# Graph and expert layers: kept rows stored as rounded part and remainder, the first edge sum in fp32r, four consecutive rows a partition in the first stage

### Which function is being tuned?

```python
def _L0_gnn_ref(feat, W_self, W_neigh, src, dst):
    h_self = feat @ W_self
    h_neigh = feat @ W_neigh
    h_sparse = _maxk(h_neigh, 32)      # the 32 largest of each row stay, the others become 0
    msg = h_sparse[src]
    summed = segment_sum(msg, dst, num_segments=n)
    deg = segment_sum(ones, dst, num_segments=n)
    return h_self + summed / maximum(deg, 1.0)[:, None]

x = x + _L0_gnn_ref(_layernorm(x), ...)
x = x + _L0_ffn_ref(_layernorm(x)[None], ...)[0]        # 8 experts of two layers and an output, mixed by a softmax gate
x = x + _L1_gnn_ref(_layernorm(x), edge_weight, ...)    # second edge sum, batch norm
x = x + _L1_ffn_ref(_layernorm(x)[None], ...)[0]        # 8 experts, each row goes to one
```

### Which lines change?

Each kept row is stored as 512 floats: the remainder (256) and the part rounded to fp32r (256). ScalarE makes the rounded part with a copy, GpSimd the remainder with a subtraction, two groups late, into a buffer of two halves that is stored three groups late. The gather brings 2 KB a row in place of 1 KB, and TensorE multiplies the selection matrix (now fp32r, its values 0 and 1) by the rounded part with the ones (258 columns) and then by the remainder (256 columns), instead of one fp32 matmul of 257 columns. In the first stage a partition holds four consecutive rows in place of rows 125 apart, so each of its transfers is one contiguous piece per partition, and each is split into partitions 0 to 111 and 112 to 124. In the second stage, the normalized rows of the layer and of the next one share the buffer of the edge sums, the first stage's rows are loaded straight into `acc`, and the transposed rows share the buffer `b_h2_full`; waits keep these uses apart.

```diff
         M = {
-            "kept": dram("kept_rows", (nodes, D)),
+            "kept": dram("kept_rows", (nodes, 2 * D)),
...
-        h = sb("a_h", [SUB, 2, PER, 2 * D])
+        h = sb("a_h", [SUB, 2, 2, PER, D])
...
         kept = sb("a_kept", [SUB, PER, D])
+        parts = sb("a_kept_parts", [SUB, 2, PER, 2, D], F32R)
...
+        PARTS = ((0, 112), (112, SUB))
+        LANDED = 16 * len(PARTS)
+
+        def rows_of(dram, g):
+
+            at = g * GRP
+            return dram[slice(at, at + GRP) if isinstance(g, int) else bass.ds(at, GRP), :].rearrange("(p j) d -> p (j d)", j=PER)
+
+        def of_group(buffer, g):
+
+            n = g % 2
+            if len(buffer.shape) == 4:
+                return buffer[:, n, :, :] if isinstance(g, int) else buffer[:, bass.ds(n, 1), :, :].rearrange("p a j d -> p (a j) d")
+            return buffer[:, n, :, :, :] if isinstance(g, int) else buffer[:, bass.ds(n, 1), :, :, :].rearrange("p a s j d -> p (a s) j d")
...
-                for j in range(PER):
-                    sp.dma_start(x[:, 0, j, :], A["x"][j * SUB:(j + 1) * SUB, :]).then_inc(x_first[j], 16)
+                def whole(buffer, low, high):
+                    return buffer[low:high].rearrange("p j d -> p (j d)")
+
+                for low, high in PARTS:
+                    sp.dma_start(whole(x[:, 0, :, :], low, high), rows_of(A["x"], 0)[low:high]).then_inc(x_first, 16)
...
                 def zero_sums(g):
-                    rows = M["sum0"][bass.ds(g * GRP, GRP) if not isinstance(g, int) else slice(g * GRP, g * GRP + GRP), :]
-                    sp.dma_start(rows.rearrange("(p j) c -> p (j c)", j=PER), zeros[0:SUB, 0:PER * (D + 1)]).then_inc(zeroed, 16)
+                    for low, high in PARTS:
+                        sp.dma_start(rows_of(M["sum0"], g)[low:high], zeros[low:high, 0:PER * (D + 1)]).then_inc(zeroed, 16)
...
-                    apart(sp, x_in, (g - 1) * 16, S["started"])
+                    apart(sp, x_in, (g - 1) * LANDED, S["started"])
                     apart(sp, hp_done, (g - (XRING - 1)) * PER, S["started"])
-                    sp.dma_start(half(x, g), rows_of(A["x"], g)).then_inc(x_in, 16)
+                    for low, high in PARTS:
+                        sp.dma_start(whole(half(x, g), low, high), rows_of(A["x"], g)[low:high]).then_inc(x_in, 16)
...
                     apart(sp, h_done, g * PER + 2 * PER, S["started"])
-                    apart(sp, xs_out, g * 16, S["started"])
-                    sp.dma_start(rows_of(M["xs"], g), half(h, g)[:, :, 0:D]).then_inc(xs_out, 16)
-
-                def store_kept(g, n):
-
-                    apart(sp, kept_out[n], g * 16, S["started"])
-                    apart(sp, kept_done, g * PER + (2 * n + 2), S["started"])
-                    sp.dma_start(rows_of(M["kept"], g, 2 * n, 2), kept[:, 2 * n:2 * n + 2, :]).then_inc(kept_out[n], 16)
+                    apart(sp, xs_out, g * LANDED, S["started"])
+                    for low, high in PARTS:
+                        sp.dma_start(rows_of(M["xs"], g)[low:high], whole(of_group(h, g)[:, 0, :, :], low, high)).then_inc(xs_out, 16)
+
+                def store_kept(g):
+
+                    apart(sp, kept_out, g * LANDED + LANDED, S["started"])
+                    apart(sp, low_done, g + 1, S["started"])
+                    for low, high in PARTS:
+                        sp.dma_start(rows_of(M["kept"], g)[low:high], of_group(parts, g)[low:high].bitcast(F32).rearrange("p j n d -> p (j n d)")).then_inc(kept_out, 16)
 
                 def group(g, m, more=True):
                     if more:
                         load_x(g + 2)
                     if m is not None:
                         load_raw(g + 1, m)
+                    zero_sums(g)
                     store_xs(g - 1)
-                    if not isinstance(g, int) or g > 1:
-                        store_kept(g - 2, 1)
-                    zero_sums(g)
-                    store_kept(g - 1, 0)
+                    if not isinstance(g, int) or g >= 3:
+                        store_kept(g - 3)
...
+                    nc.scalar.activation(of_group(h, g)[:, :, j, :], hp[j][0:SUB, :].rearrange("p (s d) -> p s d", s=2), ACT.Copy).then_inc(h_done, 1)
+
+                def high_part(g):
+
+                    act.wait_ge(kept_done, g * PER + PER)
+                    apart(act, kept_out, g * LANDED, S["started"])
+                    nc.scalar.activation(of_group(parts, g)[:, :, 1, :], kept[:, :, :], ACT.Copy).then_inc(high_done, 1)
...
                             nc.scalar.activation(piece_of(W[names[m]][0], expert_of(g, m)), half(raw, g), ACT.Copy).then_inc(first_done, 1)
+                            if not isinstance(g, int):
+                                high_part(g - 2)
...
-                    apart(pool, kept_out[j // 2], g * 16, S["started"])
-                    nc.gpsimd.tensor_tensor(kept[:, j, :], mask[:, :], slot_of(h, g, j)[:, D:2 * D], ALU.mult).then_inc(kept_done, 1)
+                    if j == 0 and (not isinstance(g, int) or g > 0):
+                        apart(pool, low_done, g, S["started"])
+                    nc.gpsimd.tensor_tensor(kept[:, j, :], mask[:, :], of_group(h, g)[:, 1, j, :], ALU.mult).then_inc(kept_done, 1)
...
+                def low_part(g):
+
+                    pool.wait_ge(high_done, g + 1)
+                    nc.gpsimd.tensor_tensor(of_group(parts, g)[:, :, 0, :], kept[:, :, :], of_group(parts, g)[:, :, 1, :], ALU.subtract).then_inc(low_done, 1)
 
                 def group(g, m):
+                    if not isinstance(g, int):
+                        low_part(g - 2)
...
             for j in range(half * h, half * (h + 1)):
-                nc.gpsimd.indirect_dma_start(out=rows[:, r % 2, j, 0:D], out_offset=None, in_=table,
+                nc.gpsimd.indirect_dma_start(out=rows[:, r % 2, j, 0:2 * D].bitcast(F32), out_offset=None, in_=table,
...
-            nc.tensor.matmul(bank, sel[:, j, :], block[:, j, :], start=j == 0, stop=j == CH - 1).then_inc(rows_used, 1)
+            nc.tensor.matmul(bank, sel[:, j, :], block[:, j, D:], start=j == 0, stop=False)
+            nc.tensor.matmul(bank[:, 0:D], sel[:, j, :], block[:, j, 0:D], start=False, stop=j == CH - 1).then_inc(rows_used, 1)
...
-        rows = sb("b_rows", [128, 2, CH, D + 1])
+        rows = sb("b_rows", [128, 2, CH, 2 * D + 2], F32R)
+        ones = sb("b_ones", [128, 2])
         at_base = sb("b_at_base", [128, WIN])
-        sel = sb("b_sel", [128, CH, WIN])
+        sel = sb("b_sel", [128, CH, WIN], F32R)
...
-        sums = sb("b_sums", [SUB, PER, D + 1])
-        xs = sb("b_xs", [SUB, PER, D])
+        sums = sb("b_sums_or_normed", [SUB, PER, D + 1])
         deg = sb("b_deg", [SUB, 2, PER])
...
-        xn = sb("b_xn", [SUB, PER, D])
-        xnT = sb("b_xnT", [128, KD, GRP])
+        xn = sums[:, :, 0:D]
...
+        xnT = h_full[1]
...
+        xl = xn
...
-                    apart(sp, acc_done, g * PER + PER, S["started"])
+                    if not isinstance(g, int) or g > 0:
+                        apart(sp, xnT_ps_done, g * KD, S["started"])
+                        apart(sp, xl_out, g * 16 - 16, S["started"])
+                        apart(sp, x2_out, g * 16 - 16, S["started"])
                     sp.dma_start(sums[:, :, :], group_rows(M["sum0"], g)).then_inc(sums_in, 16)
-                    sp.dma_start(xs[:, :, :], group_rows(M["xs"], g)).then_inc(sums_in, 16)
+                    sp.dma_start(half(acc, g), group_rows(M["xs"], g)).then_inc(sums_in, 16)
...
+                        if k == 0:
+
+                            act.wait_ge(rest_done, g * (2 * KD * E0) + 2 * KD)
...
+                                if e == 0 and layer == 1:
+                                    act.wait_ge(logit_ps_done, g + 1)
+                                    act.wait_ge(x_rest_done, g * KD + KD)
...
-                    if not isinstance(g, int) or g > 1:
-
-                        dve.wait_ge(x2_out, g * 16 - 16)
                     for j in range(PER):
-                        nc.vector.scalar_tensor_tensor(out=slot_of(acc, g, j), in0=sums[:, j, 0:D], scalar=deg[:, 1, j:j + 1], in1=xs[:, j, :],
+                        nc.vector.scalar_tensor_tensor(out=slot_of(acc, g, j), in0=sums[:, j, 0:D], scalar=deg[:, 1, j:j + 1], in1=slot_of(acc, g, j),
...
+                        dve.wait_ge(xnT_ps_done, min(g + 2, G) * KD if isinstance(g, int) else g * KD + 2 * KD)
```

More of the change, by code:

```diff
@@ L241, in first_linear @@
         hp = [pb(f"a_hp{j}", [128, 512]) for j in range(PER)]
-        x_first = [sem(f"a_x_first{j}") for j in range(PER)]
+        x_first = sem("a_x_first")
         x_in = sem("a_x_in")
@@ L260, in first_linear @@
         kept_done = sem("a_kept_done")
-        kept_out = [sem(f"a_kept_out{n}") for n in range(PER // 2)]
+        kept_out = sem("a_kept_out")
+        high_done = sem("a_kept_high_done")
+        low_done = sem("a_kept_low_done")
         xs_out = sem("a_xs_out")
@@ L285, in expert_of @@
```

(74 more changed lines are left out.)

### What did one profiled run look like?

The page is one execution under the profiler, slowest core; times in us unless marked ns, Lnnn a source line. Parts: engine busy times, 40 slices in busy tenths (PEclk is TensorE's granted clock), DMA queues, the critical chain, the costliest instruction groups (busy, mean ns, idle before and its releaser), DMA issues. The chain is left out here.

```text
span 6425.3 us, 113540 instructions
## 1 busy us (share of the span) xinstructions
PE 5021.0 (78%) x24460; PEld 4102.7 (64%) x24461; DVE 3212.1 (50%) x8980; ACT 2145.2 (33%) x3814; POOL 4128.1 (64%) x4302
## 2 busy tenths in 40 slices
PE   7755999999999999999956666666666665557998
PEld 3324788888888888888744444444444443557998
DVE  7762555555555656565533333333333332555665
ACT  3321445454445545554500000000000002555665
POOL 3446777777777677777257777777777772334554
PEclk8777999999999999999977787888877886558999
DMA  3333444444444444444244555555554554652221
GB/s 134 127 119 93 113 122 115 122 114 122 117 117 121 113 118 119 124 111 121 58 140 145 156 156 152 157 156 156 156 156 147 156 157 137 171 151 92 70 69 39
DMA packets 464754, 806.41 MB, mean 126 GB/s; under 512 B 83981, under 2 KB 333650, under 8 KB 464586
## 3 DMA queue, kind: packets, MB, share of 16 engines
q0 software_dynamic: 212096, 505.03, 30.3%
q1 hardware_dynamic: 215831, 244.40, 12.0%
q10 hardware_dynamic: 36658, 55.44, 2.5%
HBM read 606.84 MB, written 199.97 MB: 126 GB/s over the span
## 5 line engine op out<-in xcount | busy, mean ns | idle before, releaser
L696 POOL DMA_INDIRECT b_rows<-kept_rows,b_index x1664 | 1713.9, 1030 | 709.3 <-issue 441.7
L1413 POOL DMA_INDIRECT c_rows<-x_normed,c_index x1664 | 1582.0, 951 | 648.7 <-issue 476.0
L1440 PE MATMUL c_sum_ps<-c_rows,c_sel 128*128 128x256 f32 x3328 | 1104.0, 497 | 788.2 <-DMA c_rows<-x_normed,c_index 502.7
L1440 PEld LDWEIGHTS c_sum_ps<-c_rows,c_sel 128*128 128x128 f32 x3328 | 807.1, 251 | 1091.8 <-issue 484.6
L1104 ACT ACTIVATE b_h_part<-b_h_ps,b_shift,b_g 128x500 fp32r<-128x500 f32 x800 | 614.1, 768 | 905.4 <-PE b_h_ps L969 904.0
L729 PE MATMUL b_sum_ps<-b_rows,b_sel 128*128 x3328 | 791.1, 390 | 100.5 <-DVE b_sel L775 53.5
L729 PEld LDWEIGHTS b_sum_ps<-b_rows,b_sel 128*128 128x128 f32 x3328 | 637.9, 194 | 222.8 <-issue 126.2
L1244 DVE TENSOR_TENSOR b_h_part<-b_h_full,b_h_part 128x500 fp32r<-128x500 f32 x800 | 532.4, 679 | 489.9 <-ACT b_h_full L1104 372.3
L1001 PE MATMUL b_y_ps<-first_of_Wo,b_h_part 128*128 128x256 f32 x3200 | 662.7, 300 | 61.9 <-DVE b_h_part L1244 58.4
L1484 ACT ACTIVATE c_sums_columns<-c_t_ps 128x500 f32<-128x500 f32 x50 | 27.0, 585 | 1899.5 <-PE c_t_ps L1450 1899.5
L1515 DVE TENSOR_TENSOR c_win<-c_sum_ps,c_so_far 128x256 f32<-128x256 f32 x208 | 88.3, 425 | 1076.7 <-PE c_sum_ps L1440 786.4
(11 more groups left out here) (249 smaller groups left out, 7766.6 us busy)
## 6 DMA issues: line engine op xcount, KB each, us to landing
sum<-b_win POOLq DMA_DIRECT2D x208, 128.5 KB, 3.4
b_rows<-kept_rows,b_index POOLq DMA_INDIRECT x1664
c_rows<-x_normed,c_index POOLq DMA_INDIRECT x1664, 2.8
c_so_far<-sum SPq DMA_DIRECT2D x208, 128.0 KB
sum<-c_win SPq DMA_DIRECT2D x208, 128.0 KB
expert_rows<-c_zeros ACTq DMA_DIRECT2D x32, 520.0 KB, 4.5
f_w<-in_L_ffn_w POOLq DMA_DIRECT2D x16, 1024.0 KB, 8.3
f_rows<-expert_rows SPq DMA_DIRECT2D x49, 260.0 KB, 2.7
```

The source lines that it names most:

```text
L696: nc.gpsimd.indirect_dma_start(out=rows[:, r % 2, j, 0:D], out_offset=None, in_=table, in_offset=bass.IndirectOffsetOnAxis(ap=index[:, r, ...
L1413: nc.gpsimd.indirect_dma_start(out=rows[:, r, j, :], out_offset=None, in_=M["xl"], in_offset=bass.IndirectOffsetOnAxis(ap=index[:, r, j:j ...
L1440: nc.tensor.matmul(sum_ps[:, r % 2, 0:D], sel[:, r % 2, j, :], rows[:, r, j, :], start=j == 0, stop=j == CH - 1).then_inc(rows_used, 1)
```

### What were the times without the change?

| what | before |
|---|---|
| median of three runs | 6428.55 us (6420.85 to 6430.84) |
| the profiled execution: its own time, its span | 6426.99 us, 6425.3 us |
| busy over the span: PE, DVE, ACT, POOL | 78%, 50%, 33%, 64% |
| window 100 to 500 us (mostly first stage): MATCH_REPLACE8 on DVE | 320 of them, 16 a group |
| window 1500 to 2000 us (second stage): PE, DVE, ACT, POOL busy | 485.05, 294.00, 245.93, 372.70 us of 500 |
| the same window: granted TensorE clock, DMA share, GB/s | 0.99, 0.48, 120 |
| window 3000 to 3200 us (the second stage runs out): PE, POOL busy | 188.53, 80.19 us of 200 |
| window 3200 to 3400 us (third stage begins): PE busy, granted clock | 115.04 us of 200, 0.76 |
| blocks added to the first sum in the window 1500 to 2500 us | 79 (12.7 us a block) |

### Faster or slower?

Run time went down by 0.87%.

| | before | changed |
|---|---|---|
| median | 6428.9 us (6420.85 to 6430.84) | 6372.1 us (6365.76 to 6376.44) |
| ratio of the changed kernel to the one before | | 0.9913, 95% interval 0.9896 to 0.993 |
| the profiled execution's span | 6425.3 us | 6374.3 us |
| start to the first transposition of the dense layer (TensorE) | 608.7 us | 574.4 us |
| from there to the layer's last matmul of `b_y_ps` | 2632.3 us | 2615.5 us |

The kernel became 0.9% faster, 57 us, where 268 us were forecast, and the measured time lies outside the range of 6080 to 6300 us. Of the 51 us between the two spans, 34 came ahead of the dense layer and 17 in it; behind it nothing changed.

What follows compares the result with a forecast made beforehand. The prediction took TensorE as the second stage's limit, nearly tied with GpSimd after the change. From 6428 us it subtracted 240 (285 less 45) and 30 for the first stage: 6158, rounded to 6160 us, range 6080 to 6300 us.

Steps and rivals of the forecast that it cites:

- The price on TensorE: Second stage: a block's edge-sum matmuls on TensorE should cost about 1.95 us instead of 3.37 us, 1.4 us less.
- TensorE's savings alone: Second stage: 1.4 us a block over about 200 blocks between expert work, 285 us before anything is taken off.
- the near tie with GpSimd: Second stage: GpSimd needs 11.4 us a block against TensorE's 11.3 us; 45 us off, also for ScalarE and VectorE, leaves 240.
- the strongest way to be slower: Second stage: 2 KB gathers occupy GpSimd or its queue 1.4 us, not 1.03; block 14.3 us, near 6720 us; slower 0.09.
- The first stage: Two-half buffer and larger pieces remove most store and mask waits: 40 us over 25 groups, less 10 us, gains 30 us.
- The added subtraction: First stage, GpSimd: about 2.5 us a group, scaled from 0.73 us for 256 columns, fitting into its free time.

### Why was the prediction wrong?

**The main cause of the measured outcome.** The change made TensorE's part of the first edge sum 1.46 us a block cheaper, but the gathers that feed it could not come faster, and it doubled their bytes. The kernel went from 6428.9 to 6372.1 us. With half the gathers left out (TensorE's work unchanged) it took 6099.4 us, and with 1 KB rows but all gathers 6260.2 us. So of the 273 us between 6372.1 and 6099.4, the doubled bytes account for 112 us, and the number of gathers GpSimd issues for another 161 us. In the dense layer alone, by the profiled executions, these are about 107 and 124 us; nearly all the rest lies in the nine blocks ahead of it, which run at the pace of the gathers. With one gather of eight left out the kernel took 6235.6 us: 137 us less for an eighth of the gathers and of the bytes. With all gathers, but without TensorE's whole multiplication by the remainder, the kernel took 6375.7 us: more work taken from TensorE gained nothing.

**The price on TensorE: right.** 1.95 us a block was forecast from the spacing of fp32r matmuls that were already there, and 1.91 us was measured. With half the gathers left out the dense layer lost 248 us of its 2632 us, where the sum had 285 us for TensorE's savings alone. That this is close to the 240 us forecast for the change, after 45 us were taken off for waits, is chance: in this run GpSimd had half as many gathers to issue, and TensorE did not wait for rows between 1500 and 2500 us. The forecast was that of a kernel whose rows are nearly always there.

**The step that failed: the near tie with GpSimd.** The prediction saw that GpSimd needs about 11.4 us a block against 11.3 us that TensorE would leave, and took 45 us off for this and for ScalarE and VectorE. So 240 us were to be gained in the dense layer, and 17 us were. Two things were wrong in this.

First, 12.7 us and 11.3 us a block are means over a group of 500 rows. Within the group, where expert turn follows expert turn, the blocks were already 11.78 us apart (median) before the change, and 11.7 us is what GpSimd needs there: from the first gather of a block to the end of its last, the add between them included, it takes a median of 11.44 us before and 11.34 us after, and the next gather starts 0.30 us later. The nine blocks ahead of the dense layer show GpSimd's pace by itself, since it hardly waits there. Timelines of GpSimd, the first gathers of two successive blocks, before and changed:

```profile
537.86 0.95 POOL L696 DMA_INDIRECT b_rows<-kept_rows,b_index  x1 [0.30 <-issue]
...
549.03 0.95 POOL L696 DMA_INDIRECT b_rows<-kept_rows,b_index  x1 [0.31 <-issue]
```

```profile
489.73 0.94 POOL L737 DMA_INDIRECT b_rows<-kept_rows,b_index  x1 [0.30 <-issue]
...
500.90 0.94 POOL L737 DMA_INDIRECT b_rows<-kept_rows,b_index  x1 [0.30 <-issue]
```

That is 11.17 us a block with rows of 1 KB as with rows of 2 KB. So TensorE and GpSimd ran at nearly the same pace inside a group, and GpSimd had 0.1 to 0.6 us a block to give where TensorE gave up 1.46 us. The rest of the mean of 12.7 us is the stretch at the end of a group in which TensorE transposes and multiplies without taking a block. Most of GpSimd's idle time ends there, 10 to 20 us behind the start of the transposition, because only two blocks of rows fit in the buffer. Timeline of GpSimd in the changed kernel, at such an end of a group (TensorE's transposition starts at 1750.55 us):

```profile
1752.86 0.95 POOL L737 DMA_INDIRECT b_rows<-kept_rows,b_index  x1 [0.30 <-issue]
1754.11 1.22 POOL L737 DMA_INDIRECT b_rows<-kept_rows,b_index  x1 [0.30 <-issue]
1762.99 0.94 POOL L737 DMA_INDIRECT b_rows<-kept_rows,b_index  x1 [7.66 <-PE b_sum_ps L771]
```

Gathers follow each other 1.25 us apart until the buffer is full, and then GpSimd stands idle for 7.66 us. In the groups with 8 blocks its idle time beyond the 0.30 us ahead of each instruction was 8.2 us after the change (7.2 us before); what is left of the mean of 100.6 us is 92.4 us, 11.5 us a block. An engine can be 72% busy (720.56 of 1000 us) and still set the pace, when what it could do in its idle time has no place to go.

Second, TensorE ran ahead of the rows inside the group, and lost at its end most of what it had won. In the groups with 8 blocks, from the third block to the seventh, the blocks came 10.21 us apart (11.77 us before), which is all that TensorE's cheaper matmuls could give. But from the seventh to the eighth it took 13.25 us (11.77 us before), and from the eighth to the first of the next group 23.5 us (20.9 us before), all as means, so that a group won 2.9 us and not 8 times 1.46. In seven groups TensorE takes two blocks one right behind the other, and these show it best. Timeline of TensorE in the changed kernel:

```profile
1804.73 0.28 PE L770 MATMUL b_sum_ps<-b_rows,b_sel 128*128 x1
...
1807.68 0.38 PE L770 MATMUL b_sum_ps<-b_rows,b_sel 128*128 x1 [1.12 <-DVE b_sel L817]
...
1808.66 0.29 PE L771 MATMUL b_sum_ps<-b_rows,b_sel 128*128 x1
1814.92 0.58 PE L770 MATMUL b_sum_ps<-b_rows,b_sel 128*128 x1 [5.97 <-DMA b_rows<-kept_rows,b_index]
```

The second block stops in its middle for 5.97 us, since the gathers of its second half are only being issued. Groups with 9 blocks became slower by the change, 113.5 us against 109.1 us; with 1 KB rows they took 108.8 us, with half the gathers 98.0 us. The fifteen groups with 8 blocks won 43 us in all, the seven with 9 blocks lost 31 us, and the three others together (the first and the last two) won 5 us, which makes the 17 us.

**The bytes: the strongest way to be slower had the wrong mechanism.** It had a gather of 2 KB rows occupy GpSimd or its queue for 1.4 us instead of 1.03 and end near 6720 us; the gather took GpSimd 1.01 us. What the bytes lengthened is the landing, for which the sum had no term. Where TensorE stood waiting for the second half of a block, its matmul started between 2.6 and 7.6 us after the last gather had been issued, and between 2.0 and 5.5 us with 1 KB rows. The longer ones (5.5 us and more, with 1 KB rows 4.5 us and more) all fall within 20 us of the issue of the next group's loads of sums and rows, the shorter ones (up to 3.1 us, with 1 KB rows 2.1 us) all more than 75 us behind it; no run leaves these loads out. The Trainium skill says in Perfetto Trace Analysis, under DMA Instruction — SWDGE (GPSIMD), that the profile's end of a GpSimd DMA is the end of the writing of its descriptors and not of the movement of the data; this trace agrees, with 1.01 us in the rows and the data 2.6 us later at the earliest. The Trainium skill, in DMA: Bandwidth & Descriptors, under Anatomy of one DMA — SWDGE (gpsimd) path, fits a DMA with about 2 us fixed and bytes over 436 GB/s. By an estimate from that fit the second 128 KB of a gather would cost 0.3 us; the shortest waits here grew by 0.6 us and the longest by 2.1 us, and the measurement decides.

**The first stage: right.** A gain of 30 us was forecast, 40 us from the vanished wait for the store of the kept rows less 10 us for a longer end of the stage; the first gather came 36 us earlier and the dense layer's first transposition 34 us. A group of 500 rows took 16.1 us instead of 17.7 us (median), 40 us over 25 groups. VectorE's wait for the mask fell from 51.8 us in 400 us to 4.7 us in 300 us. The added subtraction, forecast at about 2.5 us a group, took 2.35 us; scaling 0.73 us to four times the columns would have given 2.9 us. No run tells apart the two-half buffer and the larger pieces.

**What stays open.** How the landings turn into 112 us is only partly told apart. One path is in the program: GpSimd issues the gathers of half a block only when those of the same half of the block before have landed, and its wait for that rose from 0.6 to 20.8 us in 1000 us by the change. Waits for landed rows on TensorE and GpSimd fell by 28 us per 1000 us with 1 KB rows, and GpSimd's wait for a free buffer by 36 us, and these waits are not additive. Neither a kernel without this wait nor a deeper buffer of rows was tried, so what the two-block reserve costs is read from the trace and not from a run. The two runs with seven gathers and without the remainder are single executions.

### What carries over to other kernels?

Compare two engines' paces in the stretch where they run side by side, and not by a mean over a whole period: the mean held a stretch without blocks, and hid that GpSimd's 11.7 us a block already met TensorE's 11.8 us. An engine that shows idle time has room only if its buffer lets it work ahead then; look at where in the period the idle time lies and how many blocks fit. When matmuls are made cheaper by carrying values in two parts, the gathers carry them too: count instructions and bytes of the feeding engine before counting TensorE's gain. And where blocks run with nothing else between them, as the nine ahead of this layer do, their distance gives the feeding engine's pace directly (11.17 us here).

### What was not expected of the hardware?

The granted clock fell with the waits. Between 600 and 3000 us the low level, 1.2 of 2.4 GHz, lasted 77 us before the change and 287 us after it (191 us with 1 KB rows, 120 us with half the gathers, 464 us without the remainder's matmuls). Shortly ahead of each of the 21 such stretches that begin between 1500 and 2500 us of the changed kernel TensorE had stood still, the longest time for between 0.6 and 6.0 us; the matmul that starts at 1814.92 us, behind a gap of 5.97 us, takes 0.58 us and the ones of the same shape ahead of the gap 0.28 us. The Trainium skill describes this level as the one of an idle array in TensorE: Matmul & The Clock Gate, Part 1; the trace agrees, with 0.95 granted where TensorE was busy 897 of 1000 us and 0.91 where it was busy 842. At half speed, 287 us against 77 us hold 105 us less TensorE work. What this cost in time is not shown: without the remainder's matmuls the low level lasted 177 us longer than in the changed kernel, and the time stayed within 4 us.
